# Two-layer transformer block on eight cores: project x ahead of the mixer, convolve into turned output

### What does this kernel compute?

```python
# conditioning: per sample b a mixer of the 32 channels, softmax over 8 kernels
h = gelu(gelu(embedding @ W0 + b0) @ W1 + b1)
att = softmax(h @ W2 + b2)                       # (64, 8)
agg_w = einsum('bk,koi->boi', att, weight)       # (64, 32, 32)
agg_b = att @ bias_k                             # (64, 32)
cond(x) = einsum('boi,bih->boh', agg_w, x) + agg_b[:, :, None]

# x: (64, 32, 512)
x = x + attn0(cond_L0(x))     # qk = y @ Wqk.T + b, v = y @ Wv.T + b, 8 heads of 8, @ Wo.T + b
x = x + ffn0(conv(x, taps=9, groups=4) + c_weight @ cond + fside)   # relu^2 MLP 1024 + latent path 256, layernorm
x = x + attn1(cond_L1(x))     # layernorm, ternary weights, int8-like activations, rope, 32 heads
x = x + ffn1(cond2_L1(x))     # top 2 of 16 experts, silu gate
```

### What does the change do?

The loads are cut and ordered anew: the first table holds only what the first products read, x comes in three layouts (as before, transposed as `xT`, and in the convolution's layout straight into `xp`), and all loads are issued from one queue. The first attention projects `xT` (`u`) ahead of the mixer, and the mixer is applied to the 192 projected columns (`qkv0`); the mixer's bias goes in as the column sums of the projection (`wsum`) times the shift. The softmax is not normalised: the sum over the exponentials, and the bias, are two extra columns of the mixer product (`kern`), and the mixer is divided when it is copied out. Bias rows are one product each (`row`) with a scaled identity (`diag`). The output product is also made in the convolution's layout (`outp`) and added to x there, and `conv` uses xp as the stationary operand, so that its output comes turned, with its bias row accumulated in the same bank; `phase`, `hp` and `hturn` go. The replication of v (`vrep`) uses 32-column tiles of the identity. The order lists of all engines are new. Steps of the rest of the network stay as they are.

```diff
-P1, P1_COLS = columns(("embT", B), ("w0", CONDS * HID), ("b01", CONDS * 2), ("w1", CONDS * HID), ("w2", CONDS * KE),
-                      ("b2", CONDS * KE))
-P2, P2_COLS = columns(("ksel", KH * P), ("delta", C), ("dmask", BT), ("wk", KH * CONDS * C),
-                      ("bk", KH * CONDS * 2 * C), ("cwT", P), ("side", 1))
-P3, P3_COLS = columns(("qkv", Q * 3 * HE0), ("conv", SHIFTS * P), ("bqk", 2 * HE0), ("bv", HE0), ("mask", H0),
-                      ("vmask", BT), ("vsel", BT * P), ("wo", D), ("gate0", Q * NE0),
-                      ("gamma", D), ("beta", D))
+P1, P1_COLS = columns(("embT", B), ("w0", CONDS * HID), ("b01", CONDS * 2))
+PW, PW_COLS = columns(("w1", CONDS * HID), ("w2", CONDS * KE), ("b2", CONDS * KE))
+KW = C + 2
+P2, P2_COLS = columns(("delta", C), ("dmask", BT), ("wk", KH * CONDS * KW), ("cwT", C), ("side", 1))
+P3, P3_COLS = columns(("qkv", Q * 3 * HE0), ("bqkv", 3 * HE0), ("mask", H0), ("vmask", BT))
+PC, PC_COLS = columns(("conv", SHIFTS * P), ("wo", D), ("gate0", Q * NE0), ("gamma", D), ("beta", D))
...
+        hid0 hid1 ctx logits turna u:0 rep wsum:1 kern.0 u:1 row.0 kern.1 kern.2 qkv0:0 qkv0:1 vrep0:0 score0:0
+        latw.0 kern.3 turnp0:0 score0:1 latw.1 val0:0 sum0:0 outp:0 turnp0:1 vrep0:1 conv:0 sum0:1 row.1 val0:1 row.2
+        latgate:0 out0:0 outp:1 up.0:0 conv:1 turns.0:0 turnf:0 up.1:0 bitsum latgate:1 out0:1 turns.1:0 down:0
...
+        sp.dma_start(pw, t["packw"]).then_inc(S["pw_in"], 16)
+        sp.dma_start(ksel, t["ksel"]).then_inc(S["pw_in"], 16)
+        sp.dma_start(p2, t["pack2"]).then_inc(S["p2_in"], 16)
+        sp.dma_start(p3[:, :], t["pack3"]).then_inc(S["front_in"], 16)
+        sp.dma_start(xT, t["xT"].rearrange("p (i q n) -> p i q n", i=NT, q=Q)).then_inc(S["front_in"], 16)
         sp.dma_start(fc1T[:, :, :], t["fc1T"].rearrange("(k p) n -> p k n", p=P)).then_inc(S["latent_in"], 16)
         sp.dma_start(expert, t["expert"].rearrange("(k p) n -> p k n", p=P)).then_inc(S["latent_in"], 16)
+        for i in range(NT):
+            sp.dma_start(xp[:, i, :].rearrange("p (b j) -> p b j", b=BT)[:, :, 1:1 + P],
+                         t["xph"].rearrange("p (i b n) -> p i b n", i=NT, b=BT)[:, i]).then_inc(S["xph_in"], 16)
+        sp.dma_start(pc[:, :], t["packc"]).then_inc(S["pc_in"], 16)
+        sp.dma_start(x[:, :, :], t["x"].rearrange("(i p) n -> p i n", p=P)).then_inc(S["x_in"], 16)
...
-        act.dma_start(p2, t["pack2"]).then_inc(S["p2_in"], 16)
-        act.dma_start(p3[:, :], t["pack3"]).then_inc(S["p3_in"], 16)
...
+            elif name == "ready":
+                a.activation(warm[:, 1:2], ones32[:, 0:1], ACT.Exp)
+                act.wait_ge(S["made"], 2)
+                copy(identb[:, :], ident[:, :]).then_inc(S["identb_made"], 1)
+            elif name == "exps":
+                act.wait_ge(S["below"], 1)
+                a.activation(att, att, ACT.Exp).then_inc(S["cond_values"], 1)
...
-                after(act, S, "hturn", i)
                 copy(hs[:, i, 0, :, :].rearrange("p q (b o) -> p b q o", b=BT),
-                     bank("hturn", i).rearrange("p (b q o) -> p b q o", b=BT, q=Q)).then_inc(S["hs_high"], 1)
+                     bank("conv", i).rearrange("p (b q o) -> p b q o", b=BT, q=Q)).then_inc(S["hs_high"], 1)
...
-        done(v.tensor_tensor(att, psum[0:B, 2, 0:CONDS * KE], p1[0:B, P1["b2"]], ALU.add))
-        done(v.tensor_reduce(att_max, att3, AX_X, ALU.max))
-        v.tensor_tensor(att3, att3, spread(att_max), ALU.subtract).then_inc(S["below"], 1)
-        dve.wait_ge(S["exped"], 1)
-        done(v.tensor_reduce(att_sum, att3, AX_X, ALU.add))
-        done(v.reciprocal(att_sum, att_sum))
-        v.tensor_tensor(att3, att3, spread(att_sum), ALU.mult).then_inc(S["shared"], 1)
...
+            elif name == "mixer":
+                c = max(0, n - NT + 1)
+                after(dve, S, "kern", 0, n)
+                tiles = range(NT) if c else (n,)
+                for k in tiles:
+                    sums = bank("kern", 0, n)[:, tiles.index(k) * KW:(tiles.index(k) + 1) * KW]
+                    done(v.reciprocal(peak_of(c)[:, k:k + 1], sums[:, C + 1:C + 2]))
+                    last = v.scalar_tensor_tensor(
+                        out=mix[:, c, k, :, :], in0=sums[:, 0:C].unsqueeze(1).broadcast_to([P, BT, C]),
+                        scalar=peak_of(c)[:, k:k + 1], in1=p2[:, P2["dmask"]].unsqueeze(2).broadcast_to([P, BT, C]),
+                        op0=ALU.mult, op1=ALU.mult)
...
+            elif name == "shift0":
+                dve.wait_ge(S["front_in"], 32)
+                dve.wait_ge(S["wsum"], 1)
+                after(dve, S, "shift_made", 0, i)
+                v.scalar_tensor_tensor(out=shift0[:, i, :], in0=bank("wsum", 1)[:, 0:3 * HE0],
+                                       scalar=shift_of(0)[:, i:i + 1], in1=p3[:, P3["bqkv"]], op0=ALU.mult,
+                                       op1=ALU.add).then_inc(S["shifted0"], 1)
...
+                w = xp[:, i, :].rearrange("p (b j) -> p b j", b=BT)[:, :, 1:1 + P]
+                v.tensor_tensor(w, bank("outp", i).rearrange("p (b j) -> p b j", b=BT), w, ALU.add)\
+                    .then_inc(S["xp"], 1)
...
-                    last = mm(bank(name, i, n)[0:2 * C, TOKENS:2 * TOKENS], bk[:, h, n, :],
-                              pair[n][:, h, :, :].rearrange("p b i -> p (b i)"), start=(h == 0), stop=(h == KH - 1))
-                last.then_inc(S["kernels"], 1)
...
+            elif name == "row":
+                pe.wait_ge(S["made"], 3)
+                if n:
+                    after(pe, S, "diag", 0, n - 1)
+                else:
+                    pe.wait_ge(S["ctx_read"], 1)
+                claim(name, 0, n)
+                lhs, rhs = (pick[:, :], diag[n - 1].rearrange("p i n -> p (i n)")) if n else (pick[0:C, :], diag_ctx)
+                mm(bank(name, 0, n)[0:2 * C, 0:TOKENS], lhs, rhs, start=True, stop=True).then_inc(S["row"], 1)
...
+            elif name == "u":
+                pe.wait_ge(S["front_in"], 32)
+                claim(name, i)
+                for q in range(Q):
+                    last = mm(bank(name, i)[:, 0:3 * HE0], xT[:, i, q, :], qkv[:, q, :], start=(q == 0),
+                              stop=(q == Q - 1))
+                last.then_inc(S["u"], 1)
+            elif name == "wsum":
+                pe.wait_ge(S["front_in"], 32)
+                claim(name, i)
+                for q in range(Q):
+                    last = mm(bank(name, i)[:, 0:3 * HE0], ones32[:, :], qkv[:, q, :], start=(q == 0),
+                              stop=(q == Q - 1))
+                last.then_inc(S["wsum"], 1)
+            elif name == "qkv0":
+                mixer0 = mix[:, 0, i, :, :].rearrange("p b o -> p (b o)")
+                after(pe, S, "u_out", i)
+                after(pe, S, "mixed", 0, i)
+                claim("qk0", i)
+                mm(bank("qk0", i)[:, 0:P], u0[:, i, 0:P], mixer0, start=True, stop=False)
+                claim("vt0", i)
+                mm(bank("vt0", i)[:, 0:HE0], mixer0, u0[:, i, P:P + HE0], start=True, stop=False)
+                after(pe, S, "shifted0", i)
+                mm(bank("qk0", i)[:, 0:P], shift0[:, i, 0:P], ident[:, :], start=False, stop=True).then_inc(S["qk0"], 1)
+                mm(bank("vt0", i)[:, 0:HE0], ident[:, :], shift0[:, i, P:P + HE0], start=False, stop=True)\
+                    .then_inc(S["vt0"], 1)
...
-            elif name == "qk0":
-                after(pe, S, "y0", i)
-                claim(name, i)
-                mm(bank(name, i)[:, 0:P], p3[0:1, P3["bqk"]], ones32[0:1, :], start=True, stop=False)
-                for q in range(Q):
-                    last = mm(bank(name, i)[:, 0:P], qkv[:, q, 0:P], y[:, i, q * P:(q + 1) * P],
-                              start=False, stop=(q == Q - 1))
-                last.then_inc(S[name], 1)
...
-                    last = mm(bank(name, i)[:, b * width:(b + 1) * width], vsel[:, b, :], src[:, i, :],
-                              start=True, stop=True)
+                    for j in range(BT):
+                        last = mm(bank(name, i)[C * j:C * j + C, b * width:(b + 1) * width], ident[:, b * C:(b + 1) * C],
+                                  src[:, i, :], start=True, stop=True)
...
-            elif name == "phase":
-
-                after(pe, S, "x1", i)
-                claim(name, i)
+            elif name == "outp":
+
+                pe.wait_ge(S["pc_in"], 16)
+                after(pe, S, "o0", i)
+                claim(name, i)
+                wo = pc[0:HE0 + 1, PC["wo"]]
                 for b in range(BT):
                     for q in range(Q):
-                        last = mm(bank(name, i)[C * q:C * q + C, b * P:(b + 1) * P], ident[:, b * C:(b + 1) * C],
-                                  x[:, i, q * P:(q + 1) * P], start=True, stop=True)
-                last.then_inc(S["phase"], 1)
+                        last = mm(bank(name, i)[C * q:C * q + C, b * P:(b + 1) * P], o0[0:HE0 + 1, i, b * C:(b + 1) * C],
```

(131 more changed lines are left out.)

350 lines of the change are left out of this document (180 added, 170 removed), and 2 rows, old and new, of the table READ_BY.

### Where does the old version spend its time?

One profiled execution on the slowest core, in us unless ns is written; L12 is line 12 of the kernel. 1 busy time (PEld: TensorE's weight loads), 2 busy tenths in 40 slices (PEclk: granted clock), 3 DMA queues, 4 the chain that ended last, 5 costly groups with the idle time before them and its releaser, 6 DMA issues.

```text
span 162.2 us, 2191 instructions; the slowest of 8 cores (159.4 to 162.2 us)
## 1 busy us (share of the span) xinstructions
PE 133.7 (82%) x801; PEld 103.4 (64%) x801; DVE 87.0 (54%) x196; ACT 66.9 (41%) x139; POOL 62.8 (39%) x69
## 2 busy tenths in 40 slices
PE   0074899999999999969899463859699999999991
PEld 0063758868568757857678242448387779998780
DVE  0002120765819414988965889969947354920431
ACT  3025104445864769902692242463671242303010
POOL 4000300916599891041089536538000059640200
PEclk9999999999999999999999999599999999999999
DMA  4999999720245865000007433224100002000011
GB/s 99 262 293 294 348 315 328 253 105 18 112 137 173 219 154 185 0 2 0 0 8 204 131 113 102 68 81 174 77 4 0 0 2 69 0 0 0 0 65 65
DMA packets 6266, 18.09 MB, mean 111 GB/s; under 512 B 496, under 2 KB 752, under 8 KB 6128
## 3 DMA queue, kind: packets, MB, share of 16 engines
q1 hardware_dynamic: 5968, 15.69, 30.8%
q10 hardware_dynamic: 288, 2.27, 5.0%
HBM read 17.43 MB, written 0.52 MB: 111 GB/s over the span
## 4 chain that ended last, share of the span: by engine, by line
PE 73%; DVE 12%; ACT 5%; DMA 4%; issue 4%; DVEq 0%; ACTq 0%
PE psum L167 12%; PE psum L166 11%; PE psum L165 11%; DMA ternary<-in_pack 4%; PE psum L1015 3%; PE psum L937 3%; PE psum L928 3%; PE psum L1086 2%; PE psum L913 2%; PE psum L909 2%; PE psum L864 2%; DVE arena L777 1%; DVE psum L609 1%; PE psum L1129 1%; PE psum L949 1%
## 5 line engine op out<-in xcount | busy, mean ns | idle before, releaser
L356 POOL TENSOR_TENSOR w_low<-stage,w_high 128x512 fp32r<-128x512 f32 (+2 forms) x42 | 49.3, 1199 | 30.2 <-ACT w_high L396 30.2
L396 ACT ACTIVATE w_high<-stage 128x512 fp32r<-128x512 f32 (+2 forms) x42 | 23.1, 593 | 5.7 <-DMA stage<-in_g 3.1
L165 PE MATMUL psum<-w_high,h_split 128*128 128x448 f32 (+2 forms) x56 | 21.6, 385 | 0.0
L167 PE MATMUL psum<-w_high,h_split 128*128 128x448 f32 (+2 forms) x56 | 20.3, 363 | 0.0
L166 PE MATMUL psum<-w_low,h_split 128*128 128x448 f32 (+2 forms) x56 | 20.3, 362 | 0.0
L396 ACT ACTIVATE arena<-psum 128x512 f32<-128x512 f32 (+3 forms) x22 | 11.2, 516 | 21.6 <-PE psum L898 5.6
L390 POOL TENSOR_TENSOR arena<-arena,choice 128x448 f32<-128x448 f32 x4 | 3.7, 934 | 28.6 <-DVE choice L823 18.9
L165 PE MATMUL psum<-w_high,inner_split 128*128 128x512 f32 x30 | 11.9, 396 | 0.0
L167 PE MATMUL psum<-w_high,inner_split 128*128 128x512 f32 x30 | 11.8, 393 | 0.0
L166 PE MATMUL psum<-w_low,inner_split 128*128 128x512 f32 x30 | 11.8, 392 | 0.0
L165 PEld LDWEIGHTS psum<-w_high,h_split 128*128 128x128 f32 x56 | 10.6, 189 | 1.8 <-issue 0.7
(11 more groups left out here) (203 smaller groups left out, 283.5 us busy)
## 6 DMA issues: line engine op xcount, KB each, us to landing
bit_stage<-in_bits SPq DMA_DIRECT2D x1, 2560.0 KB, 26.0
stage<-in_up SPq DMA_DIRECT2D x4, 512.0 KB, 17.0
stage<-in_down SPq DMA_DIRECT2D x4, 512.0 KB, 3.6
stage<-in_g SPq DMA_DIRECT2D x4, 448.0 KB, 3.6
stage<-in_u SPq DMA_DIRECT2D x4, 448.0 KB, 3.5
tables<-in_pack ACTq DMA_DIRECT2D x1, 1718.0 KB, 14.9
stage<-in_d SPq DMA_DIRECT2D x3, 512.0 KB, 3.4
tables<-in_pack SPq DMA_DIRECT2D x1, 566.0 KB, 25.6
```

The source lines that it names most:

```text
L165: pe.matmul(out, lhs[0], rhs[0], start=start, stop=False)
L167: return pe.matmul(out, lhs[1], rhs[0], start=False, stop=stop)
L356: g.tensor_tensor(low, src, f32(high), ALU.subtract).then_inc(w_low, 1)
L396: copy = lambda dst, src, **k: a.activation(dst, src, ACT.Copy, **k)
```

### How long did it take before?

| | |
|---|---|
| median of three timed runs | 164.42 us (163.8 to 164.59) |
| the profiled execution's own time | 164.02 us |
| span of its slowest core (profiled) | 162.2 us |
| spans of the other cores | 159.4 to 161.5 us |
| PE busy | 133.7 us, 82% |
| DVE busy | 87.0 us, 54% |
| ACT busy | 66.9 us, 41% |
| POOL busy | 62.8 us, 39% |
| chain that ended last, by engine | PE 73%, DVE 12%, ACT 5%, DMA 4%, issue 4% |
| DMA | 18.09 MB, mean 111 GB/s |

### Faster or slower?

New time over old: 1.012, so slower.

The changed kernel takes 166.3 us (median of 4 runs, 164.4 to 169.5) where the kernel before takes 164.4 us; the ratio is 1.012 with a 95% interval of 1.008 to 1.017. It is slower by 1.2%, and 157.0 us was predicted. (In some executions the cores of one die take longer at a lower clock; a ratio here compares mean times without those, so it can differ a little from the ratio of two medians, and where too few executions are left none is given.) The first half did get faster; the first surprise is the spread of the cores.

What follows compares the result with a forecast made beforehand. TensorE, busy without a gap from 20 to 40 us, was taken as the bound. 7.7 + 1.5 + 1.1 - 2.1 - 1.9 - 2.5 + 4.5 = 8.3 us, less 1 us taken back, gave about 157.0 us, range 152.5 to 161.5.

Steps and rivals of the forecast that it cites:

- stalls of the attention chain: Attention chain, with less work to fill it, stalls; part of the slower case, which would end at 166 us, chance 0.05.
- a net gain of 2.0 us: Ahead of the mixers: 4.5 us gained by the shorter chain, less 2.5 us charged for projections of x and column sums.
- Removed products are time taken off TensorE: From 20 to 40 us TensorE is busy without a gap, so a product taken out there is time taken off.
- the terms for this part: TensorE's full stretch: products removed 7.7, bias products 1.5, transposes 1.1 us gained; turned convolution 2.1, mixing the projections 1.9 lost.
- The turned convolution costs 2.1 us more: First layer's convolution: 24 products of 128 columns, 6.5 us, with bias about 7.4, against 5.3 before.
- The front is 4.5 us shorter: Ahead of TensorE's full stretch: first table lands earlier, Exp moves behind the first Gelu, three vector steps go; 4.5 us gained.
- the projection of x and the column sums cost 2.5 us there: Twelve products of 192 columns, about 4.9 us, fit partly into waits of the conditioning chain; 2.5 us charged.
- The low halves of the weights take back 1 us: GpSimd makes them until 61.3 us, just ahead of the first down product, and must now be earlier; 1 us lost.
- The order behind stays nearly the same, so the gain reaches the end: Behind the first down product the order stays nearly the same, so the gain reaches the end: about 157.0 us.
- The strongest way to a slower time: Attention chain stalls, more early loads delay weights and bits, second half's vector work takes back the rest: 166 us, chance 0.05.
- loads that delay the weights: At the start, the larger set of early loads delays weights and bits; part of the 166 us case, chance 0.05.
- vector work of the second half: Second half: its vector work takes back the rest of the gain; part of the 166 us case, chance 0.05.

### Why was the prediction wrong?

The main cause: TensorE's clock. The change took work off TensorE but left short waits in its list where the old kernel had a full one, and behind many of them the granted clock fell from 2.4 to 1.2 GHz, two to four times in a core for some 4 to 8 us each, where each core of the kernel before has one such fall. The mean granted clock of the cores went from 0.988 to 0.955. With nothing added but useless products in nine of these waits the clock was 0.990 again and the kernel took 161.3 us, against 166.3 us for the changed kernel and 163.9 to 164.4 us for the one before; with only the longest of these waits filled it took 163.1 us. So the change itself is worth 2.0 to 2.6 us (by the ratio of 0.988 or by the medians), and the falls of the clock cost 4 to 5 us (4.0 by the ratios, 5.0 by the medians). That turns a small gain into a loss.

The step that failed: the prediction priced every product at the full clock, let the gain of the first part reach the end unchanged, and named stalls of the attention chain only as lost time, not as something that makes the products behind them dearer. The Trainium skill's page "TensorE: Matmul & The Clock Gate" says in its section "Part 1: The HAM clock gate" that idle gaps of the engine bring it to half rate. The traces agree, with 2.88 us idle ahead of the fall at 79 us and all eight cores at 1.00 there once that gap was filled; they also show that the same gap brought a fall in only four of the eight cores of the changed kernel.

Even at full clock 161.3 us is 4.3 us above the predicted 157.0, so the clock is not the whole miss. A part of 3.3 us is the front: a net gain of 2.0 us was counted, and the mixers started 1.3 us later in the mean of the cores. Of the rest, a part was lost behind VectorE's work in the second layer, as the steps below show.

Step by step:

- Removed products are time taken off TensorE: right where it was argued. From the start of the mixers to the first router product it took 32.4 us before (17.32 to 49.70) and 26.1 after (17.69 to 43.76), a gain of 6.3 us, the size that the terms for this part gave (7.7 + 1.5 + 1.1 - 2.1 - 1.9 = 6.3). The match is in part luck: two output products (0.86 us each) moved behind this point, which flatters the new kernel, while one convolution took 5.29 us on the slow clock and one projection of x (1.38 us), counted with the front, lies in this stretch.
- The turned convolution costs 2.1 us more: mis-sized. For each tile it takes 2.88 us at full clock and 0.43 for its bias, against 2.6 before, so 1.4 us more for both tiles.
- The front is 4.5 us shorter, and the projection of x and the column sums cost 2.5 us there: this failed whole. Instead of a net gain of 2.0 us the mixers began 0.4 us later in the slowest core and 1.3 us later in the mean of the cores. The table did land 4.9 us earlier in the slowest core, and the first product started 3.5 us earlier in the mean. But the three groups of 192-column products took 2.87, 2.86 and 1.38 us, 7.1 in place of the 4.9 estimated, and the first two, 5.7 us, lay ahead of the mixers, where 2.5 us was charged. The first ran at half speed in every core and the second in six of eight, though the granted clock read 1.00; the kernel before starts slowly too (four mixer products 1.89 us at 17.3 us, 1.01 us later). With useless products put on TensorE from 1.0 us on, the second group ran at full speed in seven cores and the mixers began at 16.2 us in the mean, so a part of this cost is the slow start. That kernel still took 166.8 us, as new falls of the clock came at 21 to 33 us and one core stayed slow.
But without that early Exp the kernel took 166.5 us and in its slowest core the mixers started at 17.66 us, since the transposed x lands only at 10.24 us. So no cost of the loads is seen in the time.
- The low halves of the weights take back 1 us: not seen. From 40 to 75 us, where the feed-forward weights are used first, TensorE was busy for 34.95 of 35 us in the slowest core of the changed kernel.
- The order behind stays nearly the same, so the gain reaches the end: this failed, and even at full clock. On core 3, with the gaps filled, the second layer's mixer product of the first tile came 2.8 us earlier than before (68.76 against 71.54) and that of the second tile 4.3 us (88.49 against 92.78). The quantised projection of the second tile came only 1.4 us earlier (99.30 against 100.74), and the span was 0.9 us shorter. VectorE's chain of normalisation and quantisation lies between. Putting its old order back without filling the gaps gave 164.4 us, with single runs from 161.2 to 165.1, too wide to tell. Putting it back with the gaps filled brought that step to 97.15 us, but the time stayed at 161.3 us, so where the last of the gain goes is not settled.
- The strongest way to a slower time had the right size, 166 us, and the right beginning, an attention chain that stalls for want of work to fill it. It was given a chance of 0.05. It put the loss down to lost time and not to the clock, so the match of the number is in part luck. Of its other two parts, loads that delay the weights were not seen; vector work of the second half did take back a part, as the step before shows.

### What carries over to other kernels?

Where TensorE's list is full, taking work out of it opens waits, and the products behind a wait may run at half the clock: look at the granted clock by slices of both kernels before anything else, and compare one and the same product early and late. A few useless products into the bank that the next step overwrites are a cheap test, and here they were worth 4 to 5 us. Read such a test on all cores: with the first 10 us filled, the slowest core alone said that filling does nothing, and the other seven said the opposite. A gain ahead of a chain on another engine shrinks there, so check it at several places down the span and not only where the change acts.

### What did the runs show of the hardware?

- The same wait can bring a fall in one core and not in another. In the changed kernel 1.45 and 1.20 us busy in two stretches of 2 us came ahead of a fall to 0.50 in core 7 (convolution 5.29 us), while core 6, with 1.26 and 1.40 us, kept 1.00. A wait of 2.88 us was followed by a fall in 20 of the 32 cores of four kernels, and in none of 24 with useless products in it.
- In the changed kernel, and in those made from it that do not fill the start, the first 14 to 22 us are slow: the same products take twice as long as later (eight instructions of 192 columns 2.87 us at 10.4 us, 1.38 us at 18.1 us) though the recorded granted clock is 1.00 throughout. With TensorE filled from 1.0 us on (busy 10.57 to 10.75 of the first 12 us in cores 1, 5 and 7), three cores were at full speed from 11.1 to 11.3 us and seven from 15.3 us at the latest, but one stayed slow until about 22 us.
- A load of ScalarE's tables takes 1.28 us, and the function behind it starts 0.01 us later. The Trainium skill's page "ScalarE: Activation LUTs", section "What ACT_TABLE_LOAD costs", gives 1283 ns for the load, which agrees, and adds 1380 ns of drain, which these rows do not show; the measurement decides.
